# A six-layer decoder on one core: layers run one after another, or batch by batch inside each other's groups

### What is the reference?

```python
x = x + alibi_attention(ln(x))           # 16 heads of 8, causal, output projection
x = x + cross_attention(ln(x), ctx)      # 77 context tokens, mask, output projection
x = x + moe(ln(x))                       # shared expert + top 2 of 8 experts, hidden 256
x = x + late_attention(ln(x))            # softmax over all keys, then a causal mask on the weights
x = x + slot_attention(ln(x), ctx)       # 3 rounds, tokens are the slots, GRU update
x = x + ffn(ln(x))                       # block-quantised inputs and weights, gelu
```

### Which lines change?

One order of uses of the two ring banks is laid down for the whole kernel, without hardware loops (but for the three slot rounds). Alibi and cross become one row of 32 groups: the software pipeline does not drain between them. Tokens and projections of batch b + 1, and the results and output projection of batch b - 1, are items that stand at fixed quarters j of groups of batch b; the first cross batch is prepared in the last alibi batch, the first two moe batches in the last cross batch. The moe takes in the rest of the cross results, the slots' context and the preparation of two late batches; the first late maxima stand between its last down projections. Norms are computed by batch, with the scaling on ACT instead of DVE; the gates' exponent is a power on POOL, by batch.

The schedule:

```diff
+def batch_work(n, j):
+    ph, b, i = group_of(n)
+    work = {}
+    if ph == "alibi":
+        if b + 1 < B:
+            work = {(0, 1): ("tokens", ph, b + 1), (0, 3): ("queries", ph, b + 1), (1, 1): ("keys", ph, b + 1),
+                    (2, 3): ("values", ph, b + 1)}
+        else:
+            work = {(0, 1): ("tokens", "cross", 0), (0, 3): ("queries", "cross", 0), (1, 1): ("c_keys", "cross", 0),
+                    (3, 1): ("c_values", "cross", 0)}
+        if b == B - 2:
+            work[3, 1] = ("c_turn", "cross", 0)
+    elif ph == "cross":
+        if b + 1 < B:
+            work = {(0, 1): ("tokens", ph, b + 1), (0, 3): ("queries", ph, b + 1)}
+        else:
+            work = {(0, 1): ("tokens", "moe", 0), (1, 1): ("tokens", "moe", 1), (2, 3): ("logits", "moe", 0),
+                    (3, 1): ("logits", "moe", 1)}
+    elif b + 2 < B:
+        work = {(0, 1): ("tokens", ph, b + 2), (0, 3): ("queries", ph, b + 2), (1, 1): ("keys", ph, b + 2),
+                (2, 1): ("values", ph, b + 2)}
+    else:
+        work = {(1, 3): ("tokens", "slots", b - 2)}
+    if ph != "late" and n >= NG:
+        done = (ph, b - 1) if b else ("alibi", B - 1)
+        work[1, 3] = ("results",) + done
+        work[2, 1] = ("projected",) + done
+    return [work[i, j]] if (i, j) in work else []
+MOE_WORK = {(0, 0): ("tokens", "moe", 2), (0, 1): ("results", "cross", B - 1), (0, 2): ("projected", "cross", B - 1),
+            (0, 3): ("logits", "moe", 2), (0, 6): ("tokens", "moe", 3), (0, 7): ("logits", "moe", 3),
+            (1, 1): ("s_turn", "slots", 0), (1, 2): ("s_keys", "slots", 0), (1, 3): ("s_queries", "slots", 0),
+            (1, 4): ("s_values", "slots", 0)}
+MOE_WORK.update({(1, 5 + b): ("s_rows", "slots", b) for b in range(B)})
+MOE_WORK.update({(2 + b, 2 * k): (what, "late", b)
+                 for b in range(2) for k, what in enumerate(("tokens", "queries", "keys", "values"))})
```

POOL and ACT:

```diff
+            def gate_exps(b):
+                r = slice(b * T, (b + 1) * T)
+                pool.wait_ge(sm["gate_sub"], b + 1)
+                nc.gpsimd.tensor_tensor(ex[:, r], e_base[:], shifted[:, r], ALU.pow).then_inc(sm["gate_exp"], 1)
...
-            def root_variances(ph):
-                pool.wait_ge(sm["var_done"], base[ph]["ln"] + 1)
-                for b in range(B):
-                    r = slice(b * T, (b + 1) * T)
-                    nc.gpsimd.tensor_tensor(rstd[:, r], rstd[:, r], half[:, r], ALU.pow).then_inc(sm["rstd_done"], 1)
...
+            def root(ph, b):
+                k, r = norm_of(ph, b), slice(b * T, (b + 1) * T)
+                pool.wait_ge(sm["var_done"], k + 1)
+                nc.gpsimd.tensor_tensor(rstd[:, r], rstd[:, r], half[:, r], ALU.pow).then_inc(sm["rstd_done"], 1)
+                pool.wait_ge(sm["rstd_done"], 2 * k + 1)
+                nc.gpsimd.tensor_tensor(shift[:, r], mean[:, r], rstd[:, r], ALU.mult).then_inc(sm["rstd_done"], 1)
...
+            def normal(ph, b):
+                act.wait_ge(sm["rstd_done"], 2 * norm_of(ph, b) + 2)
+                for t in range(T):
+                    n = b * T + t
+                    nc.scalar.activation(xn[:, b, t, :], x[:, b, t, :], ACT.Identity, scale=rstd[:, n:n + 1],
+                                         bias=shift[:, n:n + 1]).then_inc(sm["xn_ready"], 1)
...
+            def step(n):
+                end = chain_end(n)
+                if n + 2 < end:
+                    take_q(n + 2)
+                for j in range(4):
+                    exps(n, j)
+                    if j == 0 and n not in (0, LATE):
+                        take_sums(n - 1)
+                    if j == 0 and n + 2 < end and group_of(n + 2)[0] != "alibi":
+                        take_k(n + 2)
+                    for norm in normals_in(n, j):
+                        normal(*norm)
+                    for use in batch_work(n, j):
+                        take(use)
```

DVE:

```diff
-            def layer_norms(ph):
...
-            def normalised(ph, b):
-                dve.wait_ge(sm["rstd_done"], base[ph]["ln"] * B + b + 1)
-                for t in range(T):
-                    n = b * T + t
-                    nc.vector.tensor_scalar(xn[:, b, t, :], x[:, b, t, :], mean[:, n:n + 1], rstd[:, n:n + 1],
-                                            ALU.subtract, ALU.mult).then_inc(sm["xn_ready"], 1)
...
+            def batch(n, j):
+                ph, b, i = group_of(n)
+                if (ph, b, i, j) == ("cross", 3, 3, 1):
+                    gate_weights(0)
+                for use in batch_work(n, j):
+                    take(use)
+                if ph == "cross" and b in (1, 2) and j == 2 and i < 3:
+                    round_weights(b - 1, i)
+                if ph == "late" and b and (i, j) == (1, 2):
+                    add_late(b - 1)
+            def step(n):
+                end = chain_end(n)
+                for j in range(3):
+                    if j == 1 and n + 2 < end and group_of(n + 2)[0] == "alibi":
+                        take_k(n + 2)
+                    if n + 1 < end:
+                        maxima(n + 1, j + 1)
+                    if j == 1 and n not in (0, LATE):
+                        normalise(n - 1)
+                    batch(n, j)
+                if n + 2 < end:
+                    maxima(n + 2, 0, last=2)
+                if n + 1 < end:
+                    finish_q(n + 1)
+                if n + 2 < end:
+                    maxima(n + 2, 0, first=2)
+                batch(n, 3)
...
+                for k in range(3):
+                    add_expert(B - 1, EXPERTS - 3 + k)
+                    maxima(LATE, k)
+                layer_norm("late", B - 1)
```

PE:

```diff
+            asked = []
+            def take_bank(use):
+                assert RING_ORDER[len(asked)] == use, (len(asked), use)
+                asked.append(use)
+                pe.wait_ge(sm["a_free"], RING[use] + 1)
+                return ring_bank[:, RING[use] % 2]
...
+            def bring(use):
+                what, ph, b = use
+                w0 = first_column.get(ph)
+                lo, hi = xTl[:, 0], xTh[:, 0]
+                if what == "tokens":
+                    pe.wait_ge(sm["xn_ready"], (norm_of(ph, b) + 1) * T)
+                    dst = take_bank(use)
+                    for t in range(T):
+                        last = nc.tensor.transpose(dst[:, t * P:(t + 1) * P], xn[:, b, t, :], id32[:])
+                elif what == "results":
+                    freed("out", number(ph, b, NG - 1))
+                    dst = take_bank(use)
+                    for t in range(T):
+                        last = nc.tensor.transpose(dst[:, t * P:(t + 1) * P], O[:, b, t, :], id32[:])
+                elif what in ("queries", "keys"):
+                    freed("tokens", ph, b)
+                    if b == 0:
+                        pe.wait_ge(sm["ready_split"], w_ready[ph])
...
+                    if j == 1 and not first:
+                        turn_sums(n - 1)
+                    for use in batch_work(n, j):
+                        bring(use)
+                if n + 3 < end:
+                    pe.wait_ge(sm["qfin_done"], n + 2)
+                    select_q(n + 3)
...
+                        for use in moe_work(b, e):
+                            bring(use)
+                        if b == B - 1 and e in (1, 5):
+                            if e == 5:
+                                pe.wait_ge(sm["kf_done"], LATE + 1)
+                            select_q(LATE + (e == 5))
+                        if b == B - 1 and e in (3, 7):
+                            select_k(LATE + (e == 7))
+                maxima(LATE, 0)
                 down(B - 1, EXPERTS - 2)
+                maxima(LATE, 1)
...
+            bring(START[0])
+            bring(START[1])
+            select_q(0)
+            bring(START[2])
+            select_k(0)
+            bring(START[3])
+            pe.wait_ge(sm["kf_done"], 1)
+            select_q(1)
+            select_k(1)
+            for j in range(4):
+                maxima(0, j)
+            maxima(1, 0)
+            turn_maxima(0, 2)
+            pe.wait_ge(sm["qfin_done"], 1)
+            select_q(2)
+            for n in range(LATE):
+                step(n)
+            moe()
+            maxima(LATE, 3)
+            maxima(LATE + 1, 0)
+            turn_maxima(LATE, LATE + 2)
+            pe.wait_ge(sm["qfin_done"], LATE + 1)
+            select_q(LATE + 2)
+            for n in range(LATE, 3 * GROUPS):
+                step(n)
```

More of the change, by code:

```diff
@@ L64 @@
 GROUPS = B * NG
+LATE = 2 * GROUPS
 CREDIT = 2
 PV_CREDIT = 8
-SET_UP = 13
-LN_STEPS = B * T + 5
+SET_UP = 14
 MOE_ADDS = 1 + T * (EXPERTS - 1)
[L72 to L110, removed]
@@ new lines, with group_of, number, chain_end @@
+SPLITS = 16
+def group_of(n):
+    return KINDS[n // GROUPS], n // NG % B, n % NG
+def number(ph, b, i):
+    return KINDS.index(ph) * GROUPS + b * NG + i
+def chain_end(n):
+    return LATE if n < LATE else 3 * GROUPS
+UNITS_AT, SUMS_AT = {}, {}
+_u = _s = 0
```

(200 more changed lines are left out.)

1384 lines of the change are left out of this document (544 added, 840 removed).

### What did one profiled run look like?

The page is one execution under the profiler, slowest core; times in us unless marked ns, Lnnn a source line. Parts: engine busy times, 40 slices in busy tenths (PEclk is TensorE's granted clock), DMA queues, the critical chain, the costliest instruction groups (busy, mean ns, idle before and its releaser), DMA issues.

```text
span 1026.1 us, 19239 instructions
## 1 busy us (share of the span) xinstructions
PE 861.9 (84%) x7045; PEld 444.9 (43%) x7045; DVE 688.1 (67%) x1504; ACT 525.4 (51%) x726; POOL 341.6 (33%) x357
## 2 busy tenths in 40 slices
PE   2899999985788867999996789999999958797645
PEld 1355555553444544666664233333333323343324
DVE  5767777747444446888884877777777747446687
ACT  1256556552455434454454246665665646577444
POOL 2233534421222331000001246657666540220344
PEclk9789999997899997999995889999999988898857
DMA  9000000010000000000000000000000000000001
GB/s 273 24 1 2 1 1 0 2 47 1 1 1 1 1 1 1 1 1 1 0 0 0 1 1 2 1 2 2 0 0 1 2 1 1 0 0 0 0 1 42
DMA packets 3885, 10.68 MB, mean 10 GB/s; under 512 B 1110, under 2 KB 1622, under 8 KB 3491
## 3 DMA queue, kind: packets, MB, share of 16 engines
q1 hardware_dynamic: 3824, 9.83, 3.0%
HBM read 8.78 MB, written 1.05 MB: 10 GB/s over the span
## 4 chain that ended last, share of the span: by engine, by line
PE 53%; issue 16%; DVE 12%; POOL 10%; ACT 6%; DMA 1%; POOLq 1%; SPq 0%; DVEq 0%; ACTq 0%
PE pair_bank L1341 12%; PE sum_bank L1558 7%; POOL diag L463 6%; PE ring_bank L1476 6%; PE pair_bank L1509 5%; PE sum_bank L1341 5%; PE ring_bank L1341 3%; PE sel_bank L1341 3%; DVE Mneg L971 3%; ACT probs L650 2%; PE ring_bank L1569 2%; DVE O L894 2%; PE pair_bank L1516 1%; POOL stage L432 1%; POOL probs L496 1%
## 5 line engine op out<-in xcount | busy, mean ns | idle before, releaser
L971 DVE TENSOR_REDUCE Mneg<-ring_bank 128x1 f16<-128x512 f32 (+3 forms) x576 | 313.3, 577 | 135.3 <-PE ring_bank L1476 59.3
L650 ACT ACTIVATE probs<-pair_bank 128x1024 f32<-128x1024 f32 (+2 forms) x256 | 238.6, 970 | 133.6 <-PE pair_bank L1509 59.4
L432 POOL TENSOR_TENSOR probs<-Kf,c 128x2048 f16<-128x2048 f16 (+1 forms) x32 | 68.9, 2153 | 197.4 <-DVE Kf L939 116.8
L463 POOL TENSOR_TENSOR diag<-probs,seen 128x256 f32<-128x256 f32 x128 | 93.0, 732 | 86.3 <-ACT probs L650 85.7
L1476 PE MATMUL ring_bank<-stage,Qr 128*128 128x512 f16 x256 | 96.4, 397 | 13.2 <-DVE Mneg L971 7.9
L1476 PE MATMUL ring_bank<-probs,Qr 128*128 128x77 f16 (+4 forms) x512 | 101.2, 261 | 6.2 <-DVE Mneg L971 2.5
L1558 PE MATMUL sum_bank<-probs,Vone 128*9 128x128 f32 (+4 forms) x1024 | 89.6, 434 | 11.3 <-ACT probs L650 10.7
L420 POOL TENSOR_TENSOR rstd<-rstd,half 128x4 f32<-128x4 f32 x20 | 20.3, 1054 | 215.5 <-DVE rstd L885 215.5
L709 ACT ACTIVATE probs<-pair_bank 128x512 f32<-128x512 f32 x72 | 42.7, 593 | 67.1 <-PE pair_bank L1341 67.0
L1509 PE MATMUL pair_bank<-Qf,stage 128*128 128x512 f16 x256 | 76.3, 383 | 0.0
L1509 PE MATMUL pair_bank<-Qf,probs 128*128 128x512 f16 (+4 forms) x320 | 74.5, 320 | 1.0 <-ACT probs L650 1.0
(11 more groups left out here) (278 smaller groups left out, 1653.6 us busy)
## 6 DMA issues: line engine op xcount, KB each, us to landing
stage<-w_split_dram SPq DMA_DIRECT2D x1, 2304.0 KB, 15.9
w<-w_down_dram SPq DMA_DIRECT2D x1, 1152.0 KB, 5.1
x<-x_in_dram SPq DMA_DIRECT2D x4, 256.0 KB, 4.1
out_dram<-x SPq DMA_DIRECT2D x4, 256.0 KB, 2.3
c<-k_dram SPq DMA_DIRECT2D x1, 641.0 KB, 7.2
diag<-pen_in_dram SPq DMA_DIRECT2D x1, 616.0 KB
w<-penT_in_dram SPq DMA_DIRECT2D x1, 616.0 KB
we<-w_slots_dram SPq DMA_DIRECT2D x1, 576.0 KB, 16.9
```

The costliest lines, as they stand in the source:

```text
L432: nc.gpsimd.tensor_tensor(alone[ph][:, i, :, 0:kw], Kf[:, i % 2, 0:kw].unsqueeze(1).to_broadcast([P, GH, kw]), c16[:, K_HEAD:K_HEAD + GH]. ...
L463: nc.gpsimd.tensor_tensor(diag[:, u], probs[:, u].rearrange("p (r c) -> p r c", r=2)[:, :, k * P:(k + 1) * P], seen[:].unsqueeze(1).to_bro ...
L650: nc.scalar.activation(probs[:parts, slot].rearrange("p (a b) -> p a b", a=2)[:, :, 0:width], pair[:, :, 0:width], ACT.Exp, scale=SCALE).t ...
L971: last_part = nc.vector.tensor_reduce(Mneg[:, i % 2, t:t + tiles, 32 * g + M_ROW], bank[:, c:c + tiles * w].rearrange("p (t k) -> p t k", ...
```

### How fast was the old version?

| what | value |
|---|---|
| time, median of 3 (lowest to highest) | 1020.37 us (1018.25 to 1023.1) |
| profiled execution: time, span | 1028.19 us, 1026.1 us |
| busy: PE, DVE, ACT, POOL | 861.9, 688.1, 525.4, 341.6 us |
| share of the chain that ended last: PE, issue, DVE, POOL, ACT | 53%, 16%, 12%, 10%, 6% |

### Faster or slower?

The kernel now needs 0.52% less time.

The changed kernel takes 1014.77 us (median of 20 runs, 1011.57 to 1024.33), the kernel before 1020.56 us (20 runs): a ratio of 0.9948, 95% interval 0.9928 to 0.9969. It is faster, by half a per cent instead of the six and a half that were forecast.

A forecast was written before the change was run, and what follows sets the result against it. PE was taken to bound the groups and the moe, with waits and a clock near 0.75 between them; 1020 us less 138 removed plus 71 coming back gave 953 us, 8 times in 10 between 918 and 988.

The forecast's parts named there:

- 41 us of moved PE work: Projections, transposes and results moved into PE-bound stretches: about 20 us in alibi, 14 in the moe, 7 in late.
- 30 us of stops: Some 60 items pass a ring bank through ACT and DVE, estimated at 0.5 us of PE stall each.
- PE bounds the groups and the moe: In groups and moe PE is busy 49.55 of 50 us at full clock; the change leaves that work alone.
- About 138 us are removed: Stretches between phases total 161 us; late maxima keep 12, the slots' last batch 8, the moe's start 3.
- the start: Three batches of alibi preparation, a stretch between PE-bound work taken as about 20 us.
- 71 us come back: Inside groups and moe, moved PE work (20, 14 and 7 us) and 30 us of PE stalls return.
- the feared 2.5 us an item: Slower case: engines meet at each of 60 items and POOL's powers hold DVE; 150 us return, about 1032 us; slower 0.04.
- The moe to late stretch shrinks: Between moe and late scores near 595 us: a 50 us stretch goes, except 12 us kept for filling late maxima.

### Why was the prediction wrong?

The forecast was 953 us (918 to 988); 1014.8 us were measured. The direction was right, the size was not. A gain of over 0.5% had been given a chance of 0.94; the measured gain is 0.5%, with an interval of 0.3 to 0.7%, so that it ended on that side is luck.

**The main cause.** Overlap of the phases removed no idle time of TensorE (PE): the span less PE's busy time is 164.2 us in the profile before and 166.8 us after. The sum took 138 us of stretches between the phases away and put back 41 us of moved PE work and 30 us of stops. In the profiles 113.6 us went between the phases, and in 78.4 of them PE was at work; it stood in 35.2 alone. Inside the groups and the moe 62.6 us of work and 37.8 us of stops came back. The net of 13.2 us in the profiled executions (5.8 us in the medians) is PE's busy time, 861.9 to 846.1 us, for as many matmuls at a mean granted clock that rose from 0.920 to 0.944. The miss of 62 us is 24 us too much removed, 29 too little put back, and 7 by which the profiled executions differ more than the medians.

**"PE bounds the groups and the moe" was right only in part.** With two of three matmuls left out of the moved items and all handoffs kept, PE was busy for 10.9 us less and the span 11.8 us shorter; the alibi, cross and late stages each shrank by at least what PE lost. The stage of the moe lost 1.5 us of work and did not shrink, which is no more than untouched stages vary by (1.8 us) and leaves it open there. The forecast rested on one alibi and one moe window of 50 us; in the cross groups of the kernel before, PE was busy for only 78.1 of 95.5 us.

**"About 138 us are removed" was too much, by 24 us.** The largest miss is the start, taken as 20 us and measured as 5.9 (first group's output at 71.0 us, then 65.1). The step that failed is to take 20 us, a length that no window showed, for three batches' preparation. Its work was 9.0 us of PE's busy time in that stretch, and without it PE stood there for 3.1 us more. With that preparation put back ahead of the groups the kernel takes 1003.8 us, 11 less than with the full change. This also moves two norms forward; against a run with that alone (1013.4 us) it is 9.6 us faster by the medians and 3.1 by the profiled spans, the first scores come 8.0 us later and the alibi stage is 12.9 us shorter. Here undoing the overlap gives the better kernel.

**"71 us come back" was too little, by 29 us.** 22 of them are PE work: 62.6 us instead of 41, of which 12.6 stand in the cross groups, which the sum gave none. The stops, 37.8 us instead of 30, are about 0.6 us for each of some 60 items instead of 0.5, so the feared 2.5 us an item did not come. For an alibi batch the sum was about right: 3 + 1.8 us of work and half a microsecond for each of 6 items make 7.8 us; the trace of four groups, before and after, has 8.2:

```profile
104.50:148.90 44.40, 43.95 (x434) 24.48 (x433) 33.75 (x80) 25.31 (x32) 18.42 (x11) 1.00 0.01 1
100.90:153.50 52.60, 49.09 (x481) 27.71 (x480) 39.35 (x96) 29.50 (x40) 19.71 (x13) 1.00 0.01 1
```

The first number after the comma is PE's busy time: 5.1 us more work, and idle time of 3.5 us instead of 0.45. The cross groups grew by 18.6 us. The late groups got 7 us of work in the sum and grew by 23.2. Most of this is the addition and norm for the slots on DVE, for which the sum had no term: with these (and the two batches' transposes that follow them) moved behind the last group the late stage is 14.5 us shorter, for 6.2 us at the end, and the kernel takes 1009.0 us. By its average share DVE has time for them (it was busy for 44.27 of 60.3 us in four late groups before); but they hold DVE for 3.0 us in one piece, in which it empties no ring bank, and PE stands for 2.55 us.

**"The moe to late stretch shrinks" was right.** With the late preparation put back between moe and late groups the kernel takes 1025.0 us, 8 to 10 more than the full change. The stretch lost 34.7 us (forecast 38), but the moe paid 27.5 us for this and its other guests.

**Open.** The growth of the cross groups, and the 19 us by which the moe grew without the late preparation (slots' context, gates, the rest of cross), were read from the trace and not undone alone. In the kernel before, the last three cross groups took 14.7 us; in the changed one, with items of the moe among them, they take 23.4, which is 8.7 of the 18.6 us. The scaling of the norms on ACT, the gates' power on POOL and the code without hardware loops were in every run and were not tried apart. Whether the three partial gains add up was not run.

### What carries over to other kernels?

Before pricing an overlap, add up the critical engine's busy time in the stretch that is to go, at the clock it would have elsewhere: only the rest can be saved (here 35 of 114 us, before the gain in clock), and only if the stretch that receives the work has room on that same engine. Take each part for itself: here the late preparation paid 8 to 10 us and the alibi preparation, moved in the same way, cost 3 (by the profiled spans) to 10 us (by the medians). An item on another engine is priced by its longest unbroken hold against the depth of the buffers that the critical engine needs back, not by that engine's average share.

### What did the hardware show?

A stop of PE of 2.55 us in the late groups was followed by 3.4 us at half the clock in two of three cases (granted clock 0.50 in the window 668.6 to 672.0), so a short stop was charged more than its length: by about 1.7 us, an estimate (half of 3.4 us). With the stops gone the mean clock of the late stage was 1.00.

One 128x4 instruction of DVE took 2.88 us beside a POOL product; alone, the same line took 0.17 us. In the changed kernel:

```profile
29.96 2.88 DVE L912 TENSOR_TENSOR mean<-stats 128x4 f32<-128x4 f32 x1
32.77 0.15 DVE L913 TENSOR_TENSOR apart<-stats 128x4 f32<-128x4 f32 x1
```

```profile
29.23 3.60 POOL L503 TENSOR_TENSOR probs<-Kf,c 128x2048 f16<-128x2048 f16 x1 [0.21 <-DVE Kf L1034]
```

With the norm ahead of the projections the same instruction took 0.42 us at most in that place:

```profile
10.69 0.42 DVE L912 TENSOR_TENSOR mean<-stats 128x4 f32<-128x4 f32 x1
```

The small instruction ends when POOL's does, at 32.84 and 32.83 us; in the run without the late norms it took 2.93 us beside the same product. Beside POOL's power of 128x4 elements (at 7.12 us) it took 0.17 us. The Trainium skill, "GPSIMD Engine Reference", section 1 (Specifications), says that POOL shares its SBUF interfaces with VectorE and contends with DVE instructions that have two SBUF inputs, as this one has; the trace agrees, 2.88 us beside 0.17.

A power on POOL took 1.01 us for 128x4 elements and 5.43 us for 128x32; the four of the gates kept DVE waiting for 8.5 us in all.
